# Scores of all batches by four fp32 row-group matmuls instead of stacked high and low parts, with sums and products in halves of a chunk

**Profile.** The page is one execution under the profiler, slowest core; times in us unless marked ns, Lnnn a source line. Parts: engine busy times, 40 slices in busy tenths (PEclk is TensorE's granted clock), DMA queues, the critical chain, the costliest instruction groups (busy, mean ns, idle before and its releaser), DMA issues.

```text
span 815.9 us, 13695 instructions
## 1 busy us (share of the span) xinstructions
PE 719.1 (88%) x5005; PEld 425.6 (52%) x5005; DVE 723.8 (89%) x1499; ACT 649.3 (80%) x892; POOL 64.1 (8%) x84
## 2 busy tenths in 40 slices
PE   6699989998989989899799998999898997989785
PEld 4222676336843478335773367533783347833475
DVE  2788888998899988998889989999979998899886
ACT  4688688886988778897788969888688977889474
POOL 0101000010101001010010100001010100101000
PEclk9799989999999979999899999999899998999898
DMA  7425375245634276142852437434662428505100
GB/s 257 104 53 98 72 171 114 56 87 117 151 84 91 53 174 137 52 92 59 186 136 48 91 84 165 115 65 78 134 153 64 91 53 184 127 27 104 27 1 27
DMA packets 40978, 81.11 MB, mean 99 GB/s; under 512 B 6096, under 2 KB 23504, under 8 KB 40912
## 3 DMA queue, kind: packets, MB, share of 16 engines
q0 software_dynamic: 10368, 37.75, 22.6%
q1 hardware_dynamic: 29680, 42.29, 21.6%
q10 hardware_dynamic: 864, 0.20, 0.2%
HBM read 8.92 MB, written 4.19 MB: 16 GB/s over the span
## 4 chain that ended last, share of the span: by engine, by line
PE 39%; DVE 29%; ACT 19%; issue 9%; DMA 3%; SPq 0%; DVEq 0%; ACTq 0%; POOLq 0%
PE ps_rest L641 6%; DVE p_sb L821 6%; DVE e_sb L821 6%; PE ps_u L626 6%; ACT p_sb L471 5%; PE ps_u L726 5%; PE ps L714 5%; PE ps L586 5%; ACT p_sb L465 4%; DVE u_sb L806 3%; ACT p_sb L404 2%; DVE p_sb L937 2%; DMA acc<-u_sb 2%; PE ps L599 2%; DVE u_sb L883 2%
## 5 line engine op out<-in xcount | busy, mean ns | idle before, releaser
L404 ACT ACTIVATE p_sb<-ps 128x1024 f32<-128x1024 f32 x184 | 178.7, 1027 | 16.3 <-PE ps L586 8.7
L821 DVE SCALAR_TENSOR_TENSOR p_sb<-p_sb,clip_t 128x1024 f32<-128x1024 f32 x161 | 188.2, 1214 | 0.0
L586 PE MATMUL ps<-q_st,k_st 128*128 128x512 f32 x448 | 141.0, 426 | 12.3 <-ACT p_sb L404 7.7
L626 PE MATMUL ps_u<-p_sb,v_sb 128*32 128x512 f32 x736 | 119.8, 598 | 13.0 <-DVE acc L806 8.3
L726 PE MATMUL ps_u<-u_sb,p_sb 128*128 128x128 f32 x1024 | 130.0, 282 | 0.0
L586 PEld LDWEIGHTS ps<-q_st,k_st 128*128 128x128 f32 x448 | 73.3, 188 | 105.3 <-ACT p_sb L404 67.7
L726 PEld LDWEIGHTS ps_u<-u_sb,p_sb 128*128 128x128 f32 x1024 | 125.8, 199 | 1.2
L641 PE MATMUL ps_rest<-p_sb,ones 128*32 128x512 f32 x736 | 120.9, 601 | 0.0
L714 PE MATMUL ps<-ident,p_sb 128*128 128x128 f32 x512 | 75.1, 293 | 33.2 <-ACT p_sb L471 32.6
L465 ACT ACTIVATE p_sb<-p_sb,sd_col 128x1024 f32<-128x1024 f32 x64 | 73.2, 1143 | 22.6 <-DVE row_max L937 22.6
L413 ACT ACTIVATE u_sb<-ps_rest 128x1024 f32<-128x1024 f32 (+1 forms) x72 | 66.6, 925 | 24.1 <-PE ps_rest L641 24.1
(11 more groups left out here) (117 smaller groups left out, 885.1 us busy)
## 6 DMA issues: line engine op xcount, KB each, us to landing
acc<-u_sb POOLq DMA_DIRECT2D x40, 512.0 KB, 4.5
q_st<-u_sb SPq DMA_DIRECT2D x112, 128.0 KB, 2.3
k_st<-u_sb SPq DMA_DIRECT2D x112, 128.0 KB, 2.4
xb_sb<-rows POOLq DMA_DIRECT2D x16, 512.0 KB, 5.0
xb_sb<-x_sb POOLq DMA_DIRECT2D x16, 512.0 KB, 5.8
x_sb<-in_x SPq DMA_DIRECT2D x8, 512.0 KB, 4.1
out_dram<-u_sb SPq DMA_DIRECT2D x16, 256.0 KB, 2.3
u_sb<-in_adj SPq DMA_DIRECT2D x4, 512.0 KB, 8.4
```

What stands on the lines that cost most here:

```text
L404: act.activation(slot(g), ps[g % 2][:], ACT.Exp, scale=SCALE).then_inc(exp_ready, 1)
L586: mm = pe.matmul(ps[g % 2][:, s], k_st[:, h, j * P:(j + 1) * P], q_st[:, h, s], start=True, stop=True)
L626: mm = pe.matmul(ps_u[d, s], v_sb[:, j, d], probs(j, h, half), start=True, stop=True)
L821: dve.scalar_tensor_tensor(out=slot(g), in0=slot(g), scalar=LO, in1=clip_t[:, j, :], op0=ALU.max, op1=ALU.min).then_inc(probs_ready, 1)
```

**Old kernel.**

| what | value |
|---|---|
| median of 3 runs | 817.68 us (816.16 to 819.81) |
| the profiled execution | 817.8 us, span 815.9 us, mean granted clock 0.957 |
| PE busy | 719.1 us (88%) |
| VectorE (DVE) busy | 723.8 us (89%) |
| ScalarE (ACT) busy | 649.3 us (80%) |
| chain that ended last | PE 39%, DVE 29%, ACT 19%, issue 9% |

**Task.**

```python
x = layernorm(x + L0(x)); x = layernorm(x + L1(x))          # x: 8 x 1024 x 128, fp32

def L0(x):                     # 4 heads of 32, the keys in chunks of 128
    q, k, v = (x @ W.T + b, split into heads), one for each
    scores = clip(einsum('bhnd,bhjcd->bhnjc', q, kc) / sqrt(32), -10, 10)
    scores = where(mask == 0, -10, scores)
    attn = softmax(scores, axis=-1)          # over the 128 keys of one chunk
    ctx = einsum('bhnjc,bhjcd->bhnd', attn, vc)      # summed over the chunks
    return layernorm(ctx @ Wo.T + bo + x) * gamma + beta

def L1(h):
    Wh = h @ W
    e = leaky_relu(Wh @ a[:D] + (Wh @ a[D:]).T, 0.2)
    alpha = softmax(where(adj > 0, e, -inf), axis=-1)
    return elu(alpha @ Wh)
```

**Modification.** Every batch now does as the first did: ScalarE saves the whole fp32 queries and keys, and four matmuls of 32 rows each fill both score buffers with half the queries. The high and low parts, the stacking DMAs and their buffers are gone. The matmuls of sums and products follow in halves of a chunk: after the scores of a first half come the second half of the products of the chunk before last and the first half of the last chunk's sums, after those of a second half the other half of the sums and the first half of the products. On ScalarE the logarithm of chunk j moves from behind tile 4j+7 to behind tile 4j+6, the inverse to behind tile 4j+7, and VectorE's scale to behind tile 4j+8.

```diff
@@ -241,9 +229,9 @@
         out_ready = sem("out_ready")
         out_stored = sem("out_stored")
-        LOG_AT = {4 * j + 7: j for j in range(NT - 1)}
-        R_AT = {4 * j + (9 if j < NT - 3 else 8): j for j in range(NT - 2)}
-        SCALE_AT = {4 * j + (9 if j < NT - 3 else 8): j for j in range(NT - 2)}
+        LOG_AT = {4 * j + 6: j for j in range(NT - 1)}
+        R_AT = {4 * j + 7: j for j in range(NT - 2)}
+        SCALE_AT = {4 * j + 8: j for j in range(NT - 2)}
         SUMMED = NT - 3
         TAIL_ACT = {0: ("elu", 6), 1: ("rstd", 0), 2: ("elu", 7), 11: ("rstd", 1)}
@@ -265,23 +253,6 @@
             for t in range(NT):
                 sp.dma_start(adj_i[t], adj[t * P:(t + 1) * P, :]).then_inc(adj_loaded[t], 16)
-            def stack(i):
-
...
             def load_x(i):
                 sp.wait_ge(xb_ready, i * 32)
@@ -377,15 +345,10 @@
                     act.wait_ge(xT_ps, i * 2 + half + 1)
                     act.activation(xT[:, s], ps[0][:, s], ACT.Copy).then_inc(xT_ready, 1)
-            def high_part(i, n):
-                src, hi, done = ((ps_u, q_hi, q_ps), (ps[0], k_hi, k_ps))[n]
+            def save_qk(i, n):
+                src, dst, done = ((ps_u, q_all, q_ps), (ps[0], k_all, k_ps))[n]
                 act.wait_ge(done, i + 1)
-                act.activation(hi, src[:], ACT.Identity, bias=bias_col[:, n:n + 1]).then_inc(hi_ready, 1)
-
-            def whole_part(n):
-                src, dst, done = ((ps_u, q_all, q_ps), (ps[0], k_all, k_ps))[n]
-                act.wait_ge(done, 1)
-                act.activation(dst[:], src[:], ACT.Identity, bias=bias_col[:, n:n + 1]).then_inc(hi_ready, 1)
+                act.activation(dst[:], src[:], ACT.Identity, bias=bias_col[:, n:n + 1]).then_inc(qk_ready, 1)
             def save_v(i, src):
@@ -568,46 +531,29 @@
                                    start=True, stop=True)
                 mm.then_inc(v_ps, 1)
-            def scores(i, j, h):
-                g = j * HEADS + h
...
+            def scores(i, j, half, pairs=(0, 1)):
                 g = j * HEADS + 2 * half
-                if g == 0:
-                    pe.wait_ge(hi_ready, 2)
...
+                for pair in pairs:
+                    if g:
+                        pe.wait_ge(exp_ready, i * NT * HEADS + g)
+                    elif i:
+
+                        pe.wait_ge(pT_act, i * NT - 1 + pair)
+                        pe.wait_ge(pT_dve, i * NT - 1 + pair)
+                    else:
+                        pe.wait_ge(qk_ready, 2)
+                        pe.wait_ge(v_ready, 1)
+                    for h in (2 * pair, 2 * pair + 1):
+                        d = slice(h * DH, (h + 1) * DH)
+                        mm = pe.matmul(ps[pair][:, h % 2 * HALF:(h % 2 + 1) * HALF],
+                                       k_all[d, j * P:(j + 1) * P], q_all[d, half * HALF:(half + 1) * HALF],
+                                       start=True, stop=True)
+                    mm.then_inc(scores_ready, 1)
             def first_layer(i, tail):
                 def probs(j, h, half):
-                    if i == 0:
-                        return slot(j * HEADS + 2 * half + h // 2)[:, h % 2 * HALF:(h % 2 + 1) * HALF]
-                    return slot(j * HEADS + h)[:, half * HALF:(half + 1) * HALF]
+                    return slot(j * HEADS + 2 * half + h // 2)[:, h % 2 * HALF:(h % 2 + 1) * HALF]
                 def times_v(j, half):
                     if j and half == 0:
@@ -627,10 +573,7 @@
                     mm.then_inc(u_ready, 1)
                 def sums(j, half):
-                    if i == 0:
-                        pe.wait_ge(probs_ready, j * HEADS + 2 * half + 2)
-                    elif half == 0:
-                        pe.wait_ge(probs_ready, i * NT * HEADS + (j + 1) * HEADS)
+                    pe.wait_ge(probs_ready, i * NT * HEADS + j * HEADS + 2 * half + 2)
                     if half == 0:
                         if j:
                             pe.wait_ge(log_ready, i * (NT + 1) + j)
@@ -643,18 +586,18 @@
                     mm.then_inc(sums_ready, 1)
-                for g in range(EARLY, NT * HEADS + HEADS + LAG, 2):
-                    if g < NT * HEADS and i == 0:
...
+                for g in range(EARLY, NT * HEADS + HEADS + 2, 2):
+                    if g < NT * HEADS:
+                        scores(i, g // HEADS, g % HEADS // 2)
+                    j = g // HEADS - 1
+                    if g % HEADS == 0:
+                        if j > 0:
+                            times_v(j - 1, 1)
+                        if 0 <= j < NT:
+                            sums(j, 0)
+                    elif j >= 0:
+                        sums(j, 1)
+                        times_v(j, 0)
             def layers(i, last):
@@ -731,10 +674,10 @@
                 for t in range(1, NT):
                     turn_p(t)
                     if t == NT - 1 and not last:
-                        scores(i + 1, 0, 0)
+                        scores(i + 1, 0, 0, (0,))
                     times_wh(t - 1)
                 if not last:
-                    scores(i + 1, 0, 1)
+                    scores(i + 1, 0, 0, (1,))
                 times_wh(NT - 1)
             def turn_adj(t):
@@ -784,15 +727,6 @@
         @block.vector
         def _(dve):
-            def low_parts(i, which=(0, 1)):
-                for n, (src, hi, lo) in enumerate(((ps_u, q_hi, q_lo), (ps[0], k_hi, k_lo))):
...
             def tiles(ap):
                 return ap.rearrange("p (t f) -> p t f", f=F)
@@ -923,8 +853,6 @@
                 dve.wait_ge(rstd_ready, i * 4 + 2)
                 dve.tensor_tensor(sd_col[:], ps[1][:, 0:2 * NT].rearrange("p (t c) -> p t c", c=2),
                                   rstd_x[:].broadcast_to([P, NT, 2]), ALU.mult).then_inc(sd_ready, 1)
-                if not last:
-                    low_parts(i + 1, (0,))
                 def scale_wh():
                     dve.wait_ge(wh_ps, i + 1)
@@ -990,8 +918,6 @@
                 row_maximum(0)
                 negative(0)
-                if not last:
-                    low_parts(i + 1, (1,))
                 for t in range(NT):
                     if t + 1 < NT:
                         row_maximum(t + 1)
```

More of the change, by code:

```diff
@@ L58, in build @@
     E_SLOTS = 3
-    LAG = 2
     P_SLOTS = 2 * HEADS
@@ L93, in build @@
         xT = sb("xT", [P, N])
-        k_st = sb("k_st", [P, HEADS, N], F32R)
-        q_st = sb("q_st", [P, HEADS, N], F32R)
         q_all = sb("q_all", [P, N])
@@ L118, in build @@
         den_inv = sb("den_inv", [P, NT])
[L120 to L123, removed]
         adj_i = [(u_sb if t < 4 else p_sb)[:, 4 + t % 4, :].bitcast(I32) for t in range(NT)]
@@ L193, in build @@
         v_ps = sem("v_ps")
-        hi_ready = sem("hi_ready")
-        lo_ready = sem("lo_ready")
+        qk_ready = sem("qk_ready")
         v_ready = sem("v_ready")
-        q_stacked = sem("q_stacked")
-        k_stacked = [sem(f"k_stacked{h}") for h in range(HEADS)]
         scores_ready = sem("scores_ready")
@@ L298, in _ @@
             for i in range(B):
-                if i < B - 1:
-                    stack(i + 1)
                 store(i, 0)
@@ L324, in residuals @@
                     pool.wait_ge(z0_ready, i * 2)
-                    pool.wait_ge(k_stacked[HEADS - 1], i * 64)
                 else:
@@ L449, in layers @@
                 if not last:
-                    high_part(i + 1, 0)
+                    save_qk(i + 1, 0)
                 for half in range(NH):
@@ L459, in layers @@
                 if not last:
-                    high_part(i + 1, 1)
+                    save_qk(i + 1, 1)
                 act.wait_ge(sd_ready, i + 1)
@@ L507, in _ @@
             act.wait_ge(b_loaded, 7 * 16)
-            whole_part(0)
-            whole_part(1)
+            save_qk(0, 0)
+            save_qk(0, 1)
             def clip_block(t):
@@ L590, in direct_scores @@
-            def direct_scores(j, half):
-                g = j * HEADS + 2 * half
-                if g == 0:
-                    pe.wait_ge(hi_ready, 2)
[L594 to L603, removed]
+            def scores(i, j, half, pairs=(0, 1)):
+                g = j * HEADS + 2 * half
+                for pair in pairs:
[13 more added lines that the diff above has]
+                    mm.then_inc(scores_ready, 1)
@@ L698, in layers @@
                 if not last:
-                    pe.wait_ge(lo_ready, i * 2 + 1)
+                    pe.wait_ge(qk_ready, i * 2 + 3)
                 for t in range(NT):
@@ L708, in turn_p @@
                     if t == 0 and not last:
-                        pe.wait_ge(lo_ready, i * 2 + 2)
+                        pe.wait_ge(qk_ready, i * 2 + 4)
                     elif t >= 2:
@@ L760, in _ @@
             turn_adj(3)
-            direct_scores(0, 0)
+            scores(0, 0, 0)
             turn_adj(4)
@@ L813, in first_layer @@
                     dve.wait_ge(exp_ready, i * NT * HEADS + g + 1)
```

(5 more changed lines are left out.)

**Outcome.** Run time went up by 9.4%.

The changed kernel takes 895.3 us (median of 4 runs, 891.72 to 896.32) against 817.2 us before: a ratio of 1.094, with a 95% interval of 1.090 to 1.098. That is 78 us more. The profiled execution spans 893.1 us at a mean granted clock of 0.949.

What follows compares the result with a forecast made beforehand. The prediction took a closed ring of score matmuls and exponentials, 7.3 us a chunk with the logarithm, as the bound, leaving VectorE (5.67) slack. Later batches' +48 and the first's +6.5 made 817.7 + 55 = 873 us, range 852 to 892.

Steps and rivals of the forecast that it cites:

- The ring in the loop, 7.3 us a chunk: Score loop, every batch: both buffers refill only after both exponentials; 3.17 + 4.14 = 7.3 us a chunk, logarithm included.
- From the end of the first chunk's last exponential to the last full scale, seven chunks at 7.3 and the rest, 53 us (135 to 188): Later batches' loop: seven chunks take 51 us, last scale starts near 188 against 179.83 before; +8 us a batch.
- That this exponential ends as in the kernel before, at about 135 us: Second batch's loop start: exponential of the first chunk's last tile ends about 135, read from the kernel before's clip at 136.02.
- Minus 1.1 us a batch for the dropped low parts: VectorE: 14 low parts go; each batch's second (1.28 us) had delayed the second row maximum, so -1.1 us.
- Plus 6.5 us in the first batch: First batch's loop, already on direct scores: six or seven chunks each gain 1.0 us, +6.5 in all.
- The sum: Whole kernel: net +6.9 x 7 = +48 for later batches, +6.5 for the first; 817.7 + 55 = 873 us.
- The way to the other side, a ring that opens: Score loop: TensorE fills the first buffer early, ScalarE never idles, VectorE stays the bound; about 808 us, chance of faster 0.05.

**Why the prediction was wrong: right on the ring, too short at the loop's opening.**

The measured outcome is 895.3 us against 817.2, slower by 78 us. The main cause is that from the second batch on the scores no longer flow head by head through two buffers but go round a closed ring: both buffers are refilled only when both exponentials are done, by fp32 matmuls that last 1.14 us together (the trace has two records, or passes, for each), and the new place of the logarithm puts a further 1 us between those exponentials. A chunk takes 7.36 us where VectorE needed 5.67. Direct scores alone, with all else as before, took 864.8 us (+48); the new order of sums and products on top 881.6 (+17); the new places of logarithm, inverse and scale made up the rest (+14). These shares hold for this order of adding them: with stacked scores the order alone cost 31 us and order and places 55, so the parts overlap and do not simply add. No run had the new places with the old order, and none moved the logarithm without the inverse and the scale; its 1 us is read from the trace. That the length of the score matmuls is what costs in the direct scores was shown by a kernel in which, against direct scores alone, only the type of the saved queries and keys was changed to fp32r: one pass instead of two, about 0.5 us instead of 1.14 for a group, and 816.1 us in all, with both buffers still filled at once; its later batches took 97.2 us each, against 103.5 with two passes and 96.6 before.

Point by point:

- **The ring in the loop, 7.3 us a chunk.** Right. The prediction took 3.17 us a half chunk from the first batch of before and added 0.97 for the logarithm; measured were 3.17 and 4.19, 7.36 in all eight batches. From the first to the last full scale a later batch took 41.95 us instead of 33.56.
- **From the end of the first chunk's last exponential to the last full scale, seven chunks at 7.3 and the rest, 53 us (135 to 188).** Right: 53.2 us in the mean of the seven later batches instead of 45.05 before, 8.1 more where 8 were forecast.
- **That this exponential ends as in the kernel before, at about 135 us.** This is the step that failed, and with it the range. The prediction let the second batch's loop begin as before. Counted from the last full scale of the batch before, that exponential ended after 53.9 us in the mean instead of 51.5: 2.4 us later. TensorE's lines at the opening in batch 2 show where, first before (L586 scores, L726 the second layer's products), then after (L548 scores, L669 the same products):

```profile
127.35 0.71 PE L586 MATMUL ps<-q_st,k_st 128*128 128x512 f32 x2
127.90 1.95 PE L726 MATMUL ps_u<-u_sb,p_sb 128*128 128x128 f32 x16
...
129.60 0.70 PE L586 MATMUL ps<-q_st,k_st 128*128 128x512 f32 x2
...
131.85 1.17 PE L586 MATMUL ps<-q_st,k_st 128*128 128x512 f32 x4
```

```profile
130.00 1.13 PE L548 MATMUL ps<-q_all,k_all 32*128 32x512 f32 x4
...
131.06 2.05 PE L669 MATMUL ps_u<-u_sb,p_sb 128*128 128x128 f32 x16
...
133.04 1.13 PE L548 MATMUL ps<-q_all,k_all 32*128 32x512 f32 x4
...
136.08 1.14 PE L548 MATMUL ps<-q_all,k_all 32*128 32x512 f32 x8
```

  Each of the two openings, one pair of heads, takes TensorE 1.06 us before the next work can start, where a stacked head left it free after 0.55, and the sixteen products behind it take 1.98 us to the next scores instead of 1.70: 1.6 us in two openings, the same in all seven batches. Why the products take longer no run shows. Another 0.4 us lies behind the third scores, where the exponentials wait for the longer matmuls and an ELU of the second layer stands between the last two, and 0.4 ahead of the first scores (44.5 us after the last full scale instead of 44.1). With direct scores alone, order and places as before, the exponential also ended late, after 53.6 us, so most of this belongs to the direct scores.
- **The clock, which the prediction did not reckon with.** TensorE was idle for 2.28 us ahead of the second chunk's scores in all seven later batches, where before it was 0.66 us ahead of them. In five of the seven the granted clock then fell: in batch 2 a mean of 0.57 from 140 to 144 us, where before it had 1.00 from 137 to 145, and the two score groups took 1.38 and 1.51 us instead of 1.14. That made the second chunk 7.95 us; in the other two, behind the same idle time, the clock stayed at 1.00 and the chunk took 7.36. It is 0.4 us a batch in the mean, contained in the 53.2 us; that these still met the forecast 53 is in part luck, as the last full scale stood 1.2 us behind the last exponential and not 1.5.
- **Minus 1.1 us a batch for the dropped low parts.** Wrong. The row maximum behind them did come sooner, but the leaky ReLU that needs it waits on ScalarE for the exponential of the tile before. In the first batch it was 5.87 us instead of 6.23 from the first row maximum to the second tile's exponential, and 27.25 instead of 27.26 to the last transposes of the layer; over the first seven batches the latter was 26.7 in the mean instead of 26.4. Nothing was left. With direct scores alone, which drop the same low parts, the next batch's first scores came 44.1 us after the last full scale, as before.
- **Plus 6.5 us in the first batch.** Too much: 2.3 us. The ring cost 7.36 instead of 6.34 there too (41.92 against 36.55 us of loop, +5.4), but the earlier place of the first scale gave 3.1 us back (43.12 instead of 46.23), which the prediction left out.
- **The sum.** 7 x 6.9 + 6.5 = 55 was forecast; 7 x 10.5 + 2.3 + 1.4 = 77 was measured. The missing 3.6 us a batch are 1.1 of the low parts, 2.4 of the later start and 0.1 behind it; the first batch then gives back 4.2 once. Less either of the first two, 7.7 or 16.8 us, the measured 895.3 us would lie inside the range of 852 to 892.
- **The way to the other side, a ring that opens.** With the wait split by pair, so that TensorE may refill the first buffer during the second exponential, the kernel took 885.5 us. The ring is not opened cheaply: with the two pairs apart the scores took 2.40 us from the first to the last instead of 1.14.

The steps on the low parts and on the loop's start have the same root: the stretch between two loops was not costed by its own rows, and what was taken out of it was counted in full without asking what the next engine was doing meanwhile. That the ring itself came out at 7.36 us was reasoned and not luck. The shares of the later start are read from the traces; no run changed the opening alone.

Two heads of the direct scores took TensorE 1.13 us and four 1.14: heads on different row groups run side by side when they are issued together. The Trainium skill, page "TensorEngine Tiling (Array Packing)", section "Key Properties", says that different tiles can execute weight loads and matmuls in parallel; the traces agree for heads issued together, and the kernel with the split wait shows what it costs to issue them apart.

The head-by-head use of two buffers before kept ScalarE at work while TensorE filled the other one. The Trainium skill, page "Perfetto Trace Analysis", section "Matmuls", advises that independent matmul groups rotate through PSUM banks so that the evacuation of one overlaps the matmuls of the next; this case agrees where the fill is long, with 5.67 us a chunk where the buffers alternate and 6.34 where 1.14 us of matmuls fill both at once (7.36 with the logarithm between the exponentials). With a fill of 0.5 us, both at once kept 5.67.

**What to carry to other kernels.**

Before a producer is made to fill all of its PSUM buffers at once, add up the ring: fill, every operation that the consumer has in its queue until the last buffer is free, and the hand-overs; if that sum passes the bound engine's period, the ring is the new bound, and anything put between the consumers' operations (here a logarithm, 3.17 us a half chunk without it and 4.19 with it) adds in full. Work that reads another engine's result and stands ahead of the next scores in an in-order queue closes a second ring, so an order of issue and the places of what it waits for must be changed together. And the start of a pipelined loop is costed by itself, by rows of the opening, never by the steady period.

**What the runs showed of the hardware.**

- Two heads of fp32 scores on two row groups (32 rows, 512 columns each) took TensorE 1.13 us, four heads on four row groups 1.14 us.
- The same group in fp32r had half the records and took about 0.5 us; two heads of it, 0.50.
- TensorE's clock fell at the opening of the loop, where its waits had grown: with direct scores alone it stood idle 2.28 and 2.01 us ahead of the second chunk's two score groups, the mean granted clock was 0.68 and 0.75 in the two stretches of 6 us around them, between the levels of 1.2 and 2.4 GHz, and equal groups took 1.68 and 2.09 us. Before, with stacked scores, it was 1.00 there.
- The idle time ahead of a group did not settle it: in the changed kernel the same 2.28 us stood there in seven batches, and the clock fell in five of them (second chunk 7.95 us) and stayed at 1.00 in two (7.36 us).
- Sixteen matmuls of the second layer took 1.98 us to the next scores behind a pair of 32-row scores and 1.70 behind a stacked head of 128 rows, at a granted clock of 1.00 both times. Why is not shown.
